# The second half's maxima scores moved ahead of the first product with v, in two of a head's sixteen steps

**Profile.** How to read it: one execution, slowest core, us unless ns; L and a number is a source line. 1 busy time by engine, 2 the same in 40 slices (tenths; PEclk the granted TensorE clock), 3 DMA queues, 4 the chain that set the end, 5 groups by cost and what they waited for, 6 DMA issues and landing times.

```text
span 2934.2 us, 67972 instructions
## 1 busy us (share of the span) xinstructions
PE 2854.9 (97%) x27582; PEld 1052.0 (36%) x27582; DVE 2667.8 (91%) x2946; ACT 2480.9 (85%) x4639; POOL 636.2 (22%) x1214
## 2 busy tenths in 40 slices
PE   6999999999999999999999999999999999999997
PEld 4666664333333333333333333333333333333334
DVE  7667666999999999999999999999999999999952
ACT  4544555999999999999999999999999999999972
POOL 4666673011111111111111111111111111111110
PEclk9999997999999999999999999999999999999999
DMA  3233331111111111111111111111111111111125
GB/s 116 86 96 116 100 95 55 25 31 31 31 31 31 31 31 31 31 31 31 31 31 32 31 31 31 32 31 31 31 31 31 31 31 31 31 31 31 31 66 177
DMA packets 128700, 137.18 MB, mean 47 GB/s; under 512 B 43264, under 2 KB 111488, under 8 KB 128384
## 3 DMA queue, kind: packets, MB, share of 16 engines
q1 hardware_dynamic: 128384, 132.79, 16.7%
HBM read 88.15 MB, written 34.08 MB: 42 GB/s over the span
## 4 chain that ended last, share of the span: by engine, by line
PE 86%; ACT 5%; DVE 4%; issue 2%; DMA 1%; POOL 0%; SPq 0%; POOLq 0%; DVEq 0%; ACTq 0%
PE psum L764 37%; PE psum L729 21%; PE psum L800 17%; PE psum L635 5%; PE psum L606 4%; ACT probs L966 3%; ACT acc_sb L936 1%; DVE row_max L1390 1%; PE psum L650 1%; ACT hT L860 1%; DVE stats L1139 1%; PE psum L710 0%; DVE xnT L1163 0%; DVE h L1305 0%; DMA out_y<-y_in 0%
## 5 line engine op out<-in xcount | busy, mean ns | idle before, releaser
L1390 DVE TENSOR_REDUCE row_max<-psum 128x1 f32<-128x1024 f32 x2018 | 2297.2, 1217 | 23.8 <-PE psum L729 23.8
L966 ACT ACTIVATE probs<-psum 128x512 f32<-128x512 f32 x4096 | 2179.2, 595 | 159.2 <-PE psum L800 52.9
L764 PE MATMUL psum<-probs,v_op 128*32 128x256 f32 x15872 | 1297.6, 399 | 0.0
L800 PE MATMUL psum<-q_op,k_op 51*128 51x512 f16 x4096 | 854.4, 381 | 20.7 <-ACT probs L966 15.6
L729 PE MATMUL psum<-k_op,q_op 48*128 48x512 f16 x4066 | 808.0, 389 | 5.2 <-DVE row_max L1390 2.7
L729 PEld LDWEIGHTS psum<-k_op,q_op 48*128 48x128 f16 x4066 | 196.7, 93 | 853.1 <-DVE row_max L1390 543.5
L764 PEld LDWEIGHTS psum<-probs,v_op 128*32 128x32 f32 x15872 | 312.5, 108 | 525.2 <-issue 493.4
L800 PEld LDWEIGHTS psum<-q_op,k_op 51*128 51x128 f16 x4096 | 365.2, 94 | 252.3 <-ACT probs L966 70.9
L1118 POOL TENSOR_TENSOR acc_sb<-acc_sb,inv_rows 128x512 f32<-128x512 f32 x64 | 81.7, 1276 | 1682.1 <-DMA inv_rows<-inv_dram 1682.1
L635 PE MATMUL psum<-xnT,wf 128*128 128x512 f16 x768 | 179.0, 379 | 0.5 <-DVE v_space L1295 0.5
L867 ACT ACTIVATE parts<-qk_rot 128x512 f16<-128x512 f32 x64 | 40.2, 628 | 149.0 <-POOL qk_rot L1036 149.0
(11 more groups left out here) (121 smaller groups left out, 1200.6 us busy)
## 6 DMA issues: line engine op xcount, KB each, us to landing
qk_dram<-staged SPq DMA_DIRECT2D x64, 256.0 KB, 4.9
q_op<-qk_dram SPq DMA_DIRECT2D x128, 128.0 KB
k_op<-qk_dram SPq DMA_DIRECT2D x128, 128.0 KB
x_ln<-in_x SPq DMA_DIRECT2D x16, 512.0 KB, 4.4
x_res<-in_x SPq DMA_DIRECT2D x16, 512.0 KB, 5.3
y_dram<-y_blk SPq DMA_DIRECT2D x16, 512.0 KB, 3.4
k_op<-qk_dram SPq DMA_DIRECT2D x128, 64.0 KB
q_op<-qk_dram SPq DMA_DIRECT2D x128, 64.0 KB
```

The costliest lines, as they stand in the source:

```text
L764: mm = pe.matmul(bank(7)[32 * j:32 * j + 32, n0:n1], v_op[:, h % 2, t, :], probs[:, g3 % PROBS, j * BANK + n0:j * BANK + n1], start=(t == ...
L800: pe.matmul(bank(b), k_op[r:e, h % SLOTS, t * P:(t + 1) * P], q_op[r:e, h % SLOTS, j * BANK:(j + 1) * BANK], start=True, stop=True).then_i ...
L966: nc.scalar.activation(probs[:, g2 % PROBS, j * BANK:(j + 1) * BANK], bank(b), ACT.Exp, scale=to_score).then_inc(s2_used, 1)
L1390: nc.vector.tensor_reduce(row_max[:, hl % 2, t, half:half + 1], psum[:, 2 * half * BANK:(2 * half + 2) * BANK], AX.X, ALU.max).then_inc(s1 ...
```

**Starting point.**

| | before |
|---|---|
| time, median of 3 runs | 2934.07 us (2931.21 to 2934.49) |
| profiled execution, its own time | 2935.97 us |
| its span | 2934.2 us |
| TensorE matmul (PE) busy | 2854.9 us, 97% |
| VectorE (DVE) busy | 2667.8 us, 91% |
| ScalarE (ACT) busy | 2480.9 us, 85% |
| row maxima on VectorE (L1390) | 2297.2 us in 2018, 1217 ns each |
| exponentials on ScalarE (L966) | 2179.2 us in 4096, 595 ns each |
| share of the chain that ended last | PE 86%, ACT 5%, DVE 4% |
| of which the save of bank 7 (L936) | 1% |

**Task.**

```python
xn = _layernorm(x)                                     # x: (4, 2048, 256)
# attention
q, k, v = split(einsum('bld,ed->ble', xn, w_qkv))      # 16 heads, 16 columns each
q, k = _rope(q), _rope(k)
scores = einsum('blhd,bmhd->bhlm', q, k) * 16 ** -0.5
attn = softmax(scores)
out = einsum('bhlm,bmhd->blhd', attn, v)
# feed-forward
h = silu(einsum('bsd,hd->bsh', xn, wg)) * einsum('bsd,hd->bsh', xn, wu)
y = x + einsum('ble,de->bld', out, w_out) + einsum('bsh,dh->bsd', h, wd)
```

**Modification.** In the steps in which the product with v is a head's first or its last (`t` 0 or 15 of the head that meets v), the second half of the maxima scores is issued ahead of the first part of the product; in the other steps the order stays as it was.

```diff
             for j in range(4):
                 if j == 2:
+
+                    early = g2 >= PV_LAG and (g2 - PV_LAG) % TILES in (0, TILES - 1)
+                    if early and c < N1:
+                        max_half(c, 1)
                     weigh_v(0)
-                    if c < N1:
+                    if not early and c < N1:
                         max_half(c, 1)
```

**Outcome.** The edit cost 0.75% of the run time.

The kernel became slower: 2955.37 us (median of 6 runs, 2954.1 to 2956.45) against 2933.52 us for the kernel before (6 runs). The ratio is 1.0075, 95% interval 1.0065 to 1.0085. The loss of 21.85 us is 0.34 us for each of the 64 heads.

What follows compares the result with a forecast made beforehand. The prediction took the chain through exponentials, ScalarE's save and TensorE's wait as the bound, not VectorE: 64 heads by 0.17 to 0.2 us, 11 to 13 us lost, forecast 2945 us, range 2924 to 2953 us.

Steps and rivals of the forecast that it cites:

- VectorE's wait of 0.31 us a head: VectorE waiting for the second maxima half behind a head's last product; removing it gives about 20 us if VectorE alone set the pace.
- The rival forecast of a gain: VectorE sets the pace, slips of save and exponentials are absorbed: up to 20 us faster, 2914 us; over 0.2% faster given 0.17.
- the save had next to nothing to spare: ScalarE's save of bank 7 needs the whole last product and starts 0.08 us behind its end, at 1509.75.
- the delay stays: Behind the save, exponentials run back to back and TensorE waits for them, so 64 heads lose 11 to 13 us.
- the save starts some 0.2 us later: At a head's last product, the maxima half put in front takes TensorE 0.23 us, ending the product at about 1509.90.
- the other early step should cost nothing: The half early at a head's first product: no cost, as that product starts after the save in either order.

**Why the direction was right and the size half.**

The main cause of the loss: in a head's last step with v, the second half of the maxima scores, now in front of the product, makes the product start 0.39 us later (0.70 us behind the score tiles ahead of it, where it was 0.31 us). ScalarE's save of bank 7, in which the product lies, can only start with the product's end. TensorE's next score tile needs a bank that the first exponential behind the save frees, so TensorE itself runs later from there on, up to the next head. A usual head loses 0.38 us between ScalarE's copy of the stabilisers and its save (7.15 to 7.53 us); by the measured times the loss is 21.85 us (2933.52 to 2955.37 us), 0.34 us for each of 64 heads. With the half early in the last product's step alone the kernel took 2954.77 us, the whole loss.

- **That VectorE's wait of 0.31 us a head was not worth its 20 us: right.** The rival forecast of a gain rested on this wait. In the kernel before, with one of VectorE's reductions a head cut by half, 27.6 us less work for it, the time stayed (2932.31 us against 2932.82 us): VectorE only waited longer, 43.6 us instead of 18.7 us from 700 to 2800 us. Nor did the change take the wait away: it moved to a later half, as forecast, and grew to 33.3 us, up to 0.6 us at a time.
- **That the save had next to nothing to spare: right.** Before, its start and the product's end lay 0.08 us apart. The true slack was smaller still: the save started 1.14 us after the product's start before, and 1.13 us after it now that it waits for nothing else. After the change ScalarE waits 0.27 us for the product. With a quarter of the last product's columns left out besides the change, 13.5 us came back (2941.84 us); the same cut in the kernel before brought nothing (2932.22 us).
- **That the delay stays: right.** From the save to the next head's copy of the stabilisers it is 29.62 us before and after. The way was the one forecast, TensorE waiting for ScalarE: that wait grew from 0.25 to 0.45 us a head, from 14.6 to 25.8 us between 700 and 2800 us. The half's 0.22 us of work, gone from behind the product, came back there as waiting.
- **That the save starts some 0.2 us later, from the half's own 0.23 us on TensorE: this is the step that failed.** The half's own issue was nearly right: with the banks of the half freed sooner, the change costs 13.81 us, 0.22 us a head, where 11 to 13 us were forecast. But the half has a wait of its own that moves with it, and the forecast put it at nothing. TensorE may write the half into banks 2 and 3 only when VectorE has reduced the half of the step before, and at its new, earlier place VectorE is not done: TensorE stands 0.16 us in the trace. By the measured times this wait is the other 8 us of the 21.85 us, 0.13 us a head. The product stands behind the half in TensorE's order, so it inherited the wait, and the product started 0.39 us later instead of 0.23 us. The trace of before held a sign of it: worked out from VectorE's timeline, the reduction that frees those banks ended at about 1508.6 us, and TensorE would come to the new place at 1508.52 us, 0.22 us after the score tiles at 1508.30.
- **That the other early step should cost nothing: right in the change, but not for the reason given, and so in part by luck.** The reason given was that a head's first product starts after the save in either order. With the half early in the first product's step alone the kernel took 2945.05 us, 12.23 us more. By its trace the save is not late there: the half again waits for its banks, some 0.20 us, and ScalarE then waits 0.32 us for score tiles. In the whole change that wait is gone, since the last step's early half has let VectorE start sooner.

The Trainium skill, "Perfetto Trace Analysis", section "Identifying the Most-Contended Engine", says that the busy share of matmuls is no good measure of how close a kernel is to its roofline (the time that its matmuls would need at full rate), as pipelined matmuls look smaller in the trace. This case fits in so far as the share told nothing here: it was 97% before and after a loss of 21.85 us, and still 97% when 0.21 us a head less of TensorE's work brought nothing. How far the kernel is from its roofline no run here shows.

**What to carry to other kernels.**

When an instruction is moved forward in an engine's order, add to its own duration the wait that it brings along: look up when its buffer comes free, and compare that with the time of the new place, since what stands behind it inherits the difference. Where three engines are nearly full, a visible wait need not be the one that pays; follow the chain that ended last, ask which consumer of the delayed instruction starts at its very end, and what in turn waits for that consumer. A cut that brings nothing may have gone into a wait just behind it: look there before calling the engine free. Two moves of the same kind need not add up: here the half early in the last step alone cost 22.0 us and in the first step alone 12.2 us, but both together 21.9 us.

**What was not expected of the hardware.**

VectorE showed one wait of 0.31 us in a head of 36.8 us, and yet 27.6 us less of its work changed nothing (ratio 1.0, 0.999 to 1.0009): VectorE waited that much longer. The 0.22 us that a pair of score matmuls takes on TensorE, put ahead of one product, cost 13.8 us over 64 heads, though TensorE's work as a whole stayed the same. The time lost ahead of the save counts nearly in full in a kernel whose busy shares were 97%, 91% and 85%: 22.5 us over 62 heads of the traces, and 21.85 us in the measured times.
